# A maximum pass over high halves alone, both heads of a pair from two row groups of TensorE

## The diff under test

The maximum pass reads the high halves straight from `cut`, where the 64 rows of the first head lie above the 64 of the second, and leaves out the low half of the keys. Each of its six pieces now does both heads of the next pair in turn, one into each bank of `mx_b`; all six run during the pair before (0 to 2 in its first head, 3 to 5 in its second). The maxima of both heads are joined, transposed, copied and sent together, once a pair. ScalarE writes new high halves only when the maximum products that read the old ones are done. TensorE's side, ScalarE's new wait, and VectorE's side:

```diff
@@ -546,20 +546,24 @@
                                 c == 0, c == DC - 1)
                         mm.then_inc(pj_full, 1)
 
-                    def max_piece(n, hd, i):
-                        e, u = 12 * n + 6 * hd + i, n % 2
-                        if e >= 2:
-                            pe.wait_ge(mx_free, e - 1)
+                    def max_piece(n, i):
+
+                        if i == 0:
+                            pe.wait_ge(pj_hi, PJ_ACT["proj", n, 3] + 1)
+                        if n or i:
+                            pe.wait_ge(mx_free, 12 * n + 2 * i)
                         at = 0
                         for q, k0, w, _ in MAX_PIECES[i]:
-                            mm = pe.matmul(mx_b[:, i % 2, at:at + w], query_both[:, u, hd, q * P:q * P + P],
-                                           key_both[:, u, hd, k0:k0 + w], start=True, stop=True)
+                            for hd in range(2):
+                                half = slice(DH * hd, DH * hd + DH)
+                                mm = pe.matmul(mx_b[:, hd, at:at + w], cut[0][0][half, q * P:q * P + P],
+                                               cut[1][0][half, k0:k0 + w], start=True, stop=True)
                             at += w
                         mm.then_inc(mx_full, 1)
 
-                    def turn_maxima(n, hd):
-                        pe.wait_ge(max_ready, 2 * n + hd + 1)
-                        pe.transpose(tr_b[0:NT, 0:P], mx[:, hd, 0:NT], ident[:]).then_inc(mt_full, 1)
+                    def turn_maxima(n):
+                        pe.wait_ge(max_ready, 2 * n + 2)
+                        pe.transpose(tr_b[0:16, 0:P], mx[:].rearrange("p h c -> p (h c)"), ident[:]).then_inc(mt_full, 1)
 
                     def score_piece(n, hd, i):
                         e, u = 12 * n + 6 * hd + i, n % 2
...
@@ -705,8 +709,8 @@
                     def first_head(n):
                         g, r3 = out_couple(n), routed(n, 3)
                         t4, x6 = coming(n, 4), coming(n, 6)
-                        max_piece(n, 1, 0)
-                        max_piece(n, 1, 1)
+                        pe.wait_ge(spread_q, SPREAD * (n + 1))
+                        pe.wait_ge(spread_k, SPREAD * (n + 1))
                         pe.wait_ge(spread_m[0], 16 * (n + 1))
                         score_piece(n, 0, 0)
                         score_piece(n, 0, 1)
@@ -719,14 +723,15 @@
                             turn_x(x6, 0)
                             turn_x(x6, 1)
                         value_pieces(n, "a")
-                        max_piece(n, 1, 2)
+                        if n + 1 < NP:
+                            max_piece(n + 1, 0)
                         if g is not None:
                             project_out(g, 0)
-                        max_piece(n, 1, 3)
                         score_piece(n, 0, 2)
                         if n > 0:
                             weigh_values(n - 1, 1, (0, 1, 2))
-                        max_piece(n, 1, 4)
+                        if n + 1 < NP:
+                            max_piece(n + 1, 1)
                         score_piece(n, 0, 3)
                         if t4 is not None:
                             project_tokens(t4, 1)
...
@@ -757,10 +759,7 @@
                         r2, r3, r4 = routed(n, 2), routed(n, 3), routed(n, 4)
                         more, ahead = n + 1 < NP, n + 2 < NP
                         if more:
-                            pe.wait_ge(spread_q, SPREAD * (n + 2))
-                            pe.wait_ge(spread_k, SPREAD * (n + 2))
-                            max_piece(n + 1, 0, 0)
-                            max_piece(n + 1, 0, 1)
+                            max_piece(n + 1, 3)
                         pe.wait_ge(spread_m[1], 16 * (n + 1))
                         score_piece(n, 1, 0)
                         score_piece(n, 1, 1)
...
@@ -769,23 +768,19 @@
                         if r3 is not None:
                             logits(r3, 2)
                         value_pieces(n, "e")
+                        if more:
+                            max_piece(n + 1, 4)
                         weigh_values(n, 0, (0, 1, 2))
+                        if n > 0:
+
+                            pe.wait_ge(mt_copied, n + 1)
+                            turn_outputs(n - 1, 0)
+                        score_piece(n, 1, 2)
                         if more:
-                            max_piece(n + 1, 0, 2)
-                        if n > 0:
-
-                            pe.wait_ge(mt_copied, 2 * n + 2)
-                            turn_outputs(n - 1, 0)
-                        if more:
-                            max_piece(n + 1, 0, 3)
-                        score_piece(n, 1, 2)
+                            max_piece(n + 1, 5)
                         if ahead:
                             project(n + 2, 0)
-                        if more:
-                            max_piece(n + 1, 0, 4)
                         score_piece(n, 1, 3)
-                        if more:
-                            max_piece(n + 1, 0, 5)
                         if n > 0:
                             turn_outputs(n - 1, 1)
                         if ahead:
...
@@ -794,10 +789,10 @@
                         weigh_values(n, 0, (3,))
                         if more:
 
-                            pe.wait_ge(mt_copied, 2 * n + 2)
+                            pe.wait_ge(mt_copied, n + 1)
                             if n > 0:
                                 pe.wait_ge(at_lo, 2 * n)
-                            turn_maxima(n + 1, 0)
+                            turn_maxima(n + 1)
                         if ahead:
                             project(n + 2, 2)
                         score_piece(n, 1, 5)
...
@@ -865,6 +858,7 @@
                         if half == 0 and n > 0:
 
                             act.wait_ge(spread_q if which == 0 else spread_k, SPREAD * n)
+                            act.wait_ge(mx_full, NPIECE * n)
                         key = ("proj", n, i)
                         act.wait_ge(pj_full, PJ[key] + 1)
                         act.activation(cut[which][0][:, HALF * half:HALF * half + HALF],
...
@@ -1035,26 +1028,26 @@
                         dve.tensor_tensor(cut[which][1][:, cols], pj_bank(key)[:, 0:HALF], cut[which][0][:, cols],
                                           ALU.subtract).then_inc(pj_free, 1)
 
-                    def max_piece(n, hd, i):
-                        e = 12 * n + 6 * hd + i
+                    def max_piece(n, i):
                         if i == 0 and n > 0:
 
-                            dve.wait_ge(mt_full, 2 * n)
-                        dve.wait_ge(mx_full, e + 1)
-                        at = 0
-                        for q, k0, w, col in MAX_PIECES[i]:
-                            scores = mx_b[:, i % 2, at:at + w]
-                            if k0 + w == q * P + P:
-
-                                r = dve.tensor_tensor_reduce(scores, scores, mask_q[:, 512 - w:512], 1.0, MASKED,
-                                                             ALU.add, ALU.max, mx[:, hd, col:col + 1])
-                            else:
-                                r = dve.tensor_reduce(mx[:, hd, col:col + 1], scores, AX.X, ALU.max)
-                            at += w
-                        r.then_inc(mx_free, 1)
+                            dve.wait_ge(mt_full, n)
+                        dve.wait_ge(mx_full, NPIECE * n + i + 1)
+                        for hd in range(2):
+                            at = 0
+                            for q, k0, w, col in MAX_PIECES[i]:
+                                scores = mx_b[:, hd, at:at + w]
+                                if k0 + w == q * P + P:
+
+                                    r = dve.tensor_tensor_reduce(scores, scores, mask_q[:, 512 - w:512], 1.0, MASKED,
+                                                                 ALU.add, ALU.max, mx[:, hd, col:col + 1])
+                                else:
+                                    r = dve.tensor_reduce(mx[:, hd, col:col + 1], scores, AX.X, ALU.max)
+                                at += w
...
@@ -1361,11 +1353,12 @@
                         x_tile(0)
                         roots(2)
                         if more:
-                            max_piece(n + 1, 0, 2)
+                            max_piece(n + 1, 5)
                         x_tile(1)
                         roots(3)
                         if more:
-                            max_piece(n + 1, 0, 3)
+                            join_maxima(n + 1, 0)
+                            join_maxima(n + 1, 1)
                         roots(4)
                         if n > 0:
                             outputs_lo(n - 1, 0)
...
@@ -1298,15 +1290,15 @@
                             add_out(g, 0)
                         if r4 is not None:
                             invert_sums(r4)
-                        max_piece(n, 1, 3)
                         roots(5)
```

(71 more changed lines are left out.)

## What the kernel has to compute

```python
sim = jnp.einsum('bhid,bhjd->bhij', q, k) * SCALE
sim = jnp.where(causal_mask, jnp.asarray(-jnp.finfo(sim.dtype).max, sim.dtype), sim)
attn = jax.nn.softmax(sim, axis=-1)
out = jnp.einsum('bhij,bhjd->bhid', attn, v)
```

## Baseline

| what | before |
|---|---|
| median of three runs | 1233.54 us |
| the profiled execution: time, span | 1233.39 us, 1231.6 us |
| TensorE matmuls / VectorE / ScalarE / GpSimd busy | 85% / 64% / 54% / 50% of the span |
| chain that ended last: TensorE / VectorE / DMA | 70% / 19% / 4% |
| 100 to 825 us (most of attention): TensorE / VectorE busy | 686.65 / 534.52 us |
| the same stretch: granted clock of TensorE | 0.98 of full speed |
| maximum products (L555), all | 512 products, mean 316 ns |

### One profiled run, no edit

One profiled execution on the slowest core, in us unless ns is written; L12 is line 12 of the kernel. 1 busy time (PEld: TensorE's weight loads), 2 busy tenths in 40 slices (PEclk: granted clock), 3 DMA queues, 4 the chain that ended last, 5 costly groups with the idle time before them and its releaser, 6 DMA issues.

```text
span 1231.6 us, 27644 instructions
## 1 busy us (share of the span) xinstructions
PE 1049.3 (85%) x10264; PEld 902.7 (73%) x10264; DVE 789.8 (64%) x2303; ACT 662.6 (54%) x1572; POOL 611.7 (50%) x659
## 2 busy tenths in 40 slices
PE   1488998999998899999899999995206999999996
PEld 1356886788786788788678877864106999999996
DVE  2556669777868767867877786664682555555551
ACT  0245665666555567656466656662104555666650
POOL 4036654666654567555466655661303344444433
PEclk9689999999999999999999999998557999999999
DMA  7223321223431114331231232111204443444522
GB/s 167 63 60 66 76 55 40 62 61 63 106 86 40 40 41 94 77 89 41 47 72 41 64 81 66 41 40 47 77 3 122 95 94 71 113 115 111 120 27 26
DMA packets 71964, 86.13 MB, mean 70 GB/s; under 512 B 16870, under 2 KB 67126, under 8 KB 71846
## 3 DMA queue, kind: packets, MB, share of 16 engines
q1 hardware_dynamic: 53040, 64.01, 20.1%
q0 software_dynamic: 10576, 17.13, 7.6%
q10 hardware_dynamic: 8230, 3.42, 1.6%
HBM read 33.89 MB, written 12.73 MB: 38 GB/s over the span
## 4 chain that ended last, share of the span: by engine, by line
PE 70%; DVE 19%; DMA 4%; issue 3%; ACT 2%; POOL 1%; SPq 1%; POOLq 0%; ACTq 0%; DVEq 0%
PE pj_b L527 20%; PE y_b L1613 11%; PE h_b L1613 11%; PE mx_b L555 4%; PE st_b L573 4%; PE st_b L575 4%; DVE mx_b L1049 3%; PE o_b L599 3%; PE o_b L603 3%; PE o_b L601 3%; DMA img<-in_x 2%; DVE mx L1052 2%; PE tr_b L614 2%; PE st_b L578 1%; DVE top_i L1793 1%
## 5 line engine op out<-in xcount | busy, mean ns | idle before, releaser
L503 POOL TENSOR_TENSOR p_lo<-p,p_hi 128x512 f16<-128x512 f32 (+1 forms) x384 | 394.4, 1039 | 318.7 <-ACT p_hi L884 315.7
L883 ACT ACTIVATE p<-st_b 128x512 f32<-128x512 f32 (+1 forms) x384 | 207.7, 541 | 142.5 <-PE o_b L603 68.9
L884 ACT ACTIVATE p_hi<-st_b 128x512 f16<-128x512 f32 (+1 forms) x384 | 208.3, 542 | 0.0
L1049 DVE CUSTOM_DVE_ANT_0 mx_b<-mx_b,mask_q 128x128 f32<-128x128 f32 (+3 forms) x384 | 164.1, 467 | 23.3 <-PE mx_b L555 23.2
L575 PE MATMUL st_b<-query_max,key_max 65*128 65x512 f16 (+3 forms) x512 | 156.2, 311 | 0.0
L573 PE MATMUL st_b<-query_both,key_both 128*128 128x512 f16 (+3 forms) x512 | 150.2, 312 | 5.5 <-DMA query_max<-m_row 4.7
L599 PE MATMUL o_b<-v_hi,p_hi 128*128 128x65 f16 x1344 | 142.5, 197 | 3.3 <-DVE heads_out L1074 1.7
L555 PE MATMUL mx_b<-key_both,query_both 128*128 128x512 f16 (+3 forms) x512 | 127.5, 316 | 18.2 <-DVE mx L1049 8.6
L601 PE MATMUL o_b<-v_lo,p_hi 128*128 128x64 f16 x1344 | 141.9, 195 | 0.0
L603 PE MATMUL o_b<-v_hi,p_lo 128*128 128x65 f16 x1344 | 141.9, 196 | 0.0
L599 PEld LDWEIGHTS o_b<-v_hi,p_hi 128*128 128x128 f16 x1344 | 125.0, 99 | 21.9 <-issue 6.7
(11 more groups left out here) (168 smaller groups left out, 2816.7 us busy)
## 6 DMA issues: line engine op xcount, KB each, us to landing
w_raw<-in_L_ffn_w SPq DMA_DIRECT2D x16, 1024.0 KB, 6.5
query_both<-cut_q_hi SPq DMA_DIRECT2D x128, 96.0 KB, 2.2
query_max<-cut_q_lo SPq DMA_DIRECT2D x64, 96.0 KB, 2.2
key_both<-cut_k_hi SPq DMA_DIRECT2D x64, 96.0 KB, 2.2
key_both<-cut_k_lo SPq DMA_DIRECT2D x64, 96.0 KB, 2.2
key_max<-cut_k_hi SPq DMA_DIRECT2D x64, 96.0 KB, 2.2
ffn_rows<-xn SPq DMA_DIRECT2D x4, 768.0 KB, 4.1
out<-h_even SPq DMA_DIRECT2D x2, 768.0 KB, 5.1
```

The costliest lines, as they stand in the source:

```text
L503: pool.tensor_tensor(p_lo[:, hd, at:at + w], p32[:, e % RING32, 0:w], p_hi[:, hd, at:at + w], ALU.subtract).then_inc(p_lo_done, 1)
L883: act.activation(p32[:, e % RING32, 0:w], st_b[:, i % 2, 0:w], ACT.Exp, scale=SCALE)
L884: act.activation(p_hi[:, hd, at:at + w], st_b[:, i % 2, 0:w], ACT.Exp, scale=SCALE).then_inc(st_free, 1)
L1049: r = dve.tensor_tensor_reduce(scores, scores, mask_q[:, 512 - w:512], 1.0, MASKED, ALU.add, ALU.max, mx[:, hd, col:col + 1])
```

## On the chip

Slower: a run takes 6.1% more time than it did.

The changed kernel takes 1307.15 us (median of 4 runs, 1305.43 to 1310.13) against 1232.61 us of the kernel before on the same chip: a ratio of 1.061 with a 95% interval of 1.058 to 1.064, 74.5 us slower. The direction was forecast, the size was not: 1248 us was expected, and the range ended at 1274.

A forecast was written before the change was run, and what follows sets the result against it. TensorE was taken to set the pace in the attention, nearly always busy and in fixed order, so every wait is lost. New waits of 62 us less 45 saved gave about 15 us longer: 1248 us, range 1218 to 1274.

The forecast's parts named there:

- 62 us of new waits for VectorE: Attention, TensorE waiting because each piece fills both banks until VectorE reduces both heads: 2.0 us over 31 pairs, 62 us.
- 45 us of savings: Attention, TensorE: streaming saves 28 us, halved transposes of maxima about 3, old waits for VectorE some 15; together about 45.
- 3 for transposes: Attention, TensorE: half of the transposes of maxima go, about 3 us saved.
- Streaming the two heads side by side, a saving of 28 us: Maximum pass: second head costs only eight starts of about 0.03 us; 0.9 us saved per pair, 28 over 32 pairs; an assumption.
- Old waits that go, 15 us: TensorE's waits for VectorE before transposes of maxima and maximum products (10.1 and 7.7 us): most go, some 15 us.
- A wait of 1.2 us a pair at piece 4, because piece 3 holds both banks, 37 us in all: Second head: TensorE, ready near 496.15 us, waits for VectorE's two reductions ending near 497.3: 1.2 us per pair.
- The residue of the outputs, pushed back in VectorE's order, 0.6 us a pair: Second head: later piece and two joins push it from 499.31 to about 501.1 us; second turning of outputs waits some 0.6.
- Shorter waits in the first head, 0.2 us a pair and 6 us in all: First head of each pair: shorter waits of TensorE add 0.2 us per pair.
- The clock, not in the sum: Attention: the prediction gave no term or size for a slower clock of TensorE.
- The start of the kernel, "about even": Start of the kernel, where pieces alternate strictly with VectorE: claimed about even.

## Looking back

### Why the prediction was wrong

The prediction was a sum: 62 us of new waits for VectorE, less 45 us of savings, about 15 us slower, 1248 us. The changed kernel took 1307.15 us: the direction held, the range (to 1274 us) did not.

**The main cause.** The change made TensorE wait for VectorE's fixed order, and the clock fell behind the longer of these waits. In the attention TensorE's idle time went from 40 to 100 us, and its busy time at half clock from 26 to 53 us (an estimate from windows of 2 us), which costs another 13 us. With two entries of VectorE's order moved, and nothing else, the kernel took 1241.4 us instead of 1307.15: 66 of the 74.5 us. Moved one at a time they took off 31 us (the residue of the outputs ahead of piece 5 and the joins) and 27 us (piece 2 behind the residues of the first head; pieces are numbered 0 to 5 as in the diff, and a residue is the low half, what is left of a value when its high half is taken off). With VectorE's reductions of the maximum pass cut to 64 columns the kernel took 1230.3 us, and the whole loss was gone.

Added up for the attention, idle time grew by 60 us where the sum had 47 (62 less 15), the clock cost 13 us where it had nothing, and TensorE's work shrank by about 3 us where it had 31 (28 for streaming, 3 for transposes). So the streaming and the clock are most of what the sum missed; the waits came out nearer in total than one by one.

**Streaming the two heads side by side, a saving of 28 us: this step failed.** The two heads do start together; a group of two products of 512 columns lasts 0.39 us, as one does. What was not in the sum is that TensorE pays about 0.1 us on the way from full-row products to 64-row products and 0.1 us on the way back. A piece of 512 columns for both heads costs 0.42 us against 0.46 before, the smaller ones 0.37 against 0.33: per pair about 0.1 us is saved, 3 us in all. In the kernel before, 64-row products alone, without any second head beside them, cost 47 us. With full rows in the changed kernel the time rose by 12 us, along with 12 us more of idle time, so the row groups were worth no more than that there, not 28. The Trainium skill states in "TensorEngine Tiling (Array Packing)", Key Properties, that changing the tiling mode drains TensorE; the trace agrees that the change costs time, with its 0.10 us in and about as much out. The Trainium skill also has, in "TensorE: Matmul & The Clock Gate", Part 3: Packing small matmuls, products in different row groups run at once, and the trace agrees with that too: two heads in 0.39 us.

**Old waits that go, 15 us.** The wait for the joined maxima went (10 us to none). The waits of the maximum products for free banks did not go; in the attention they rose from 10 to 27 us (19 at piece 4, 8 at piece 1).

**A wait of 1.2 us a pair at piece 4, because piece 3 holds both banks, 37 us in all.** Right in place and cause: two reductions of a full bank lie between the two pieces, 1.28 us. Over-sized: the wait was 0.86 us in the pair shown, and 19 us over 22 waits in the attention. The Trainium skill says in "TensorEngine Tiling (Array Packing)", PSUM Bottleneck, that tiling speeds up TensorE but not the emptying of PSUM; this case's trace agrees, as VectorE's work in the attention took 532 us where it had taken 539.

**The residue of the outputs, pushed back in VectorE's order, 0.6 us a pair.** Right in place, under-sized: 29 us in 32 waits, 0.9 us each, against 19 us forecast.

**Shorter waits in the first head, 0.2 us a pair and 6 us in all: the wait that was most under-sized.** This step looked at the pieces alone and not at what stands behind them in VectorE's order. Piece 2 was put ahead of the residues that free the banks into which projections are written, so VectorE stood idle for the piece (2.2 us in the place shown) while TensorE then waited for the residues: 27 us for values, token rows and their statistics, in waits of up to 2.6 us. Another 8 us were waits of piece 1 for the banks of piece 0.

**The clock, not in the sum: this step failed too.** The long waits of the first heads drew it down to half for some microseconds each. With the order mended the busy time at half clock fell to an estimated 20 us, below that of the kernel before; with piece 2 alone moved it fell to 28 us, with the residue of the outputs alone moved to 43 us.

**The start of the kernel, "about even".** It took 4 us more (101 to 105 us).

Open: the order-mended kernel is still 0.8% slower than before, with 41 us of waits at pieces; buffers for another piece were not tried. ScalarE's new wait was not taken out by itself; with it in place the order-mended kernel is within 9 us of the kernel before, which leaves it little room.

### What to carry to other kernels

When one engine's buffer gets one deep instead of two, walk through the consumer's whole fixed order, not only the two instructions that share the buffer: whatever stands behind the blocked entry, and whoever waits for that, pays too. Moving one entry was worth 27 or 31 us here, as much as the 28 us that the change was after. Products on part of TensorE's rows paid some 0.2 us for each visit between full-row products here, and two heads side by side only just paid for it; several in a row would spread that price (two in a row on one row group cost 0.64 us), which was not tried with two heads. Where the rows of the case at hand show a slower clock behind a wait, price the slow products as well as the wait.

### What the hardware showed that was not expected

- Between full-row and 64-row products TensorE lost about 0.10 us each way, with or without a second row group in use (0.42 us for one product of 512 columns on 64 rows, and 0.42 us for two side by side; 0.24 us for one on 128 rows). A second 64-row product right behind the first added 0.22 us only, and products on 65 rows followed full-row ones without a loss (one of 512 columns, 0.22 us from its start at 707.17 us to the next start at 707.39 us).
- After a wait of 1.57 us on TensorE the granted clock went from full speed (2.4 GHz) to half (1.2 GHz) about 0.9 us after work had begun again (worked out from the mean of 0.82 between 727 and 731 us; the next 4 us had 0.75); short products went from 0.03 to 0.055 us apart. In the kernel with VectorE's order mended 48 waits for pieces, 41 us together, left a mean of 0.99 of full speed.
